# Forty-four one-column clears ahead of VectorE's loop

**Profile.** How to read it: one execution, slowest core, us unless ns; L and a number is a source line. 1 busy time by engine, 2 the same in 40 slices (tenths; PEclk the granted TensorE clock), 3 DMA queues, 4 the chain that set the end, 5 groups by cost and what they waited for, 6 DMA issues and landing times. The chain is left out here.

```text
span 1303.8 us, 30190 instructions
## 1 busy us (share of the span) xinstructions
PE 1027.9 (79%) x8766; PEld 680.0 (52%) x8766; DVE 1108.0 (85%) x2736; ACT 978.6 (75%) x1682; POOL 767.0 (59%) x1515
## 2 busy tenths in 40 slices
PE   6699999797979797979797979899897886335520
PEld 5566666565656564656565656566565563221000
DVE  6799998988989797979797979797979895688864
ACT  8788887888878687868787878787888873304863
POOL 5346776574756565747564646666564664335675
PEclk9899999898989898989898999999898996656555
DMA  4114544242424343434443444343342443938999
GB/s 142 54 60 141 145 139 128 73 134 70 129 91 122 113 120 115 118 118 118 119 118 119 118 119 118 110 115 115 89 136 63 156 138 113 338 144 338 410 419 382
DMA packets 131487, 192.70 MB, mean 148 GB/s; under 512 B 79059, under 2 KB 90291, under 8 KB 131382
## 3 DMA queue, kind: packets, MB, share of 16 engines
q1 hardware_dynamic: 119894, 166.66, 40.5%
q10 hardware_dynamic: 5984, 23.07, 4.3%
q0 software_dynamic: 5504, 1.94, 1.1%
HBM read 69.59 MB, written 101.04 MB: 131 GB/s over the span
## 5 line engine op out<-in xcount | busy, mean ns | idle before, releaser
L1304 DVE SCALAR_TENSOR_TENSOR acc<-xT_all,cw_sb,acc 128x256 f32<-128x256 f32 x768 | 347.9, 512 | 14.7 <-issue 13.6
L562 PE MATMUL WKB<-w_sb,tS 128*128 128x512 f32 x256 | 148.4, 663 | 95.2 <-DVE S L1342 94.3
L862 ACT ACT_TABLE_LOAD x136 | 174.5, 1283 | 4.7 <-POOL ident L1668 2.3
L1766 POOL TENSOR_TENSOR X<-bb 128x64 f32<-128x64 f32 x224 | 88.9, 403 | 146.1 <-DVE bb L1403 146.1
L371 POOL TENSOR_TENSOR AT<-AT,Wm 128x128 f32<-128x128 f32 x210 | 131.5, 626 | 40.6 <-DVE AT L1330 20.6
L1473 DVE SCALAR_TENSOR_TENSOR dif<-thr,st,y_all 128x1024 f32<-128x1024 f32 x64 | 82.7, 1331 | 73.7 <-issue 73.6
L600 PE MATMUL OB<-th_all,AT 128*128 128x512 f32 x256 | 125.7, 614 | 9.8 <-POOL AT L371 6.8
L909 ACT ACTIVATE acc<-xT_all,cb_sb,cw_sb 128x256 f32<-128x256 f32 x256 | 132.5, 597 | 0.6 <-DMA mb_sb<-in_mem_b 0.3
L642 PE MATMUL PR<-shT,w_rk_sb 128*64 128x128 f32 x2048 | 124.4, 274 | 3.1 <-ACT shT L918 3.1
L642 PEld LDWEIGHTS PR<-shT,w_rk_sb 128*64 128x64 f32 x2048 | 112.1, 137 | 27.6 <-issue 24.0
L550 PE MATMUL PR<-xT_all,w_sb 128*128 128x256 f32 x512 | 122.3, 385 | 0.7 <-ACT xT_all L872 0.7
(11 more groups left out here) (281 smaller groups left out, 2574.8 us busy)
## 6 DMA issues: line engine op xcount, KB each, us to landing
xin_all<-in_x SPq DMA_DIRECT2D x32, 1024.0 KB, 6.2
y_ring<-y_all SPq DMA_DIRECT2D x32, 1024.0 KB, 8.5
y_scratch<-y_all SPq DMA_DIRECT2D x32, 1024.0 KB, 10.5
own<-y_scratch SPq DMA_DIRECT2D x5, 2048.0 KB, 17.7
rows<-y_scratch SPq DMA_DIRECT2D x4, 2048.0 KB, 12.7
out<-rows ACTq DMA_DIRECT2D x8, 1024.0 KB, 18.1
out<-own ACTq DMA_DIRECT2D x6, 1024.0 KB, 18.8
RX<-RE SPq DMA_DIRECT2D x128, 32.2 KB, 1.9
```

What stands on the lines that cost most here:

```text
L562: pe.matmul(WK[h][:], tS[b][:, chunk_cols(c)], w1_sb[:, half_cols(h)], start=True, stop=False)
L862: nc.scalar.add_instruction(mybir.InstLoadActFuncSet(name=nc.get_next_instruction_name(), act_func_set_id=which))
L1304: v.scalar_tensor_tensor(acc[:, blk, :], xT[b][:, blk, i:i + T], cw_sb[:, blk, i:i + 1], acc[:, blk, :], ALU.mult, ALU.add).then_inc(e_con ...
L1766: q.tensor_tensor(x_late, b_late, ref, ALU.subtract)
```

**Old kernel.**

| | before |
|---|---|
| median of 3 runs | 1308.8 us (1306.67 to 1310.75) |
| the profiled execution: time, span | 1305.52 us, 1303.8 us |
| VectorE (DVE) busy | 1108.0 us (85%) |
| TensorE (PE) busy | 1027.9 us (79%) |
| ScalarE (ACT) busy | 978.6 us (75%) |
| GpSimd (POOL) busy | 767.0 us (59%) |
| granted TensorE clock, mean | 0.889 |

**Reference program.**

```
shift = silu(causal_depthwise_conv(x, conv_w, conv_b))
rk = shift @ in_proj_w.T;  mg = shift @ mem_gate_w.T + mem_gate_b
u = sigmoid(x @ ch_gate_w0.T @ ch_gate_w1.T + ch_gate_b1) * x
S = exp(g_t) * S + k_t * u_t;  o_t = SCALE * (r_t . S)
y = layernorm(x + o + shift * residual_weight)
tile = argmax of sign scores within the best cluster
delta = spline(y[tile's channels]) * output_scale[tile]
out = layernorm(y + y + scatter(delta))
```

**Patch.** VectorE clears 44 columns of a new tile `spare`, one column with each instruction, right after its first clear. Nothing reads `spare`, and nothing waits for the clears. All that VectorE issues afterwards, its loop included, stands 44 instructions later in its stream.

```diff
@@ -214,6 +214,7 @@
             dif = [sb(f"dif{i}", [P, D]) for i in range(CPG)]
             sg = sb("sg", [P, NB, T], F16)
+            spare = sb("spare", [P, 44])
             key_u = sb("key_u", [P, CPG], U32)
@@ -1218,6 +1219,9 @@
                 v.memset(xT[0][:, :, 0:HIST], 0.0).then_inc(s_cv, 1)
                 dve.wait_ge(s_cv, 1)
 
+                for c in range(44):
+                    v.memset(spare[:, c:c + 1], 0.0)
+
                 def bias_parts():
```

**Estimate beforehand.** The prediction took VectorE to bound the loop, with its idle time at each pass's head paid by the kernel. Removing the second stall gave 1308.8 - 13.6, or 1295.2 us; it predicted 1294 us, range 1275 to 1302 us.

**Outcome.** Faster: a run takes 6.1% less time than it did.

| | before | after |
|---|---|---|
| median | 1307.74 us of 4 runs (1306.15 to 1310.75) | 1228.26 us of 4 runs (1227.37 to 1228.48) |
| ratio, 95% interval | | 0.9388 (0.9369 to 0.9408) |
| the profiled execution: time, span | 1305.52, 1303.8 us | 1228.21, 1226.5 us |
| VectorE busy | 1108.0 us (85%) | 1127.0 us (92%) |
| granted TensorE clock, mean | 0.889 | 0.913 |

The kernel became 79.5 us faster. The busy time of VectorE rose by 19.0 us, so the whole gain is idle time: 195.8 us of its span were idle before (1303.8 less 1108.0), and 99.5 us are now (1226.5 less 1127.0).

A forecast was written before the change was run, and what follows sets the result against it.

The forecast's parts named there:

- the head of each pass binds the kernel: Head of each VectorE pass: idle there, 73.6 us and 13.6 us, is waiting for code, and the kernel pays it.
- the clears cost nothing: Start of VectorE's stream: 44 clears cost at most 78 ns each, 3.4 us, hidden by a 4.3 us transfer wait.
- the head would fall just behind the end of a line: VectorE's loop code: moved by 44, past an estimated 20 to 35 slots, the head lands just behind its block's end.
- the first stall stays: VectorE before the first difference of a pass: the wait for the head's code after the jump back stays, 73.6 us.
- The case in which both stalls go: Head of each VectorE pass: the moved body needs no fetch, 87.2 us go, for 1221.6 us; chance 5 in 100.
- removing the second stall brings 13.6 us: VectorE before the convolution tap: the wait for the next code block goes, and the kernel gains about 13.6 us.
- a line still on its way at the jump: VectorE's jump back: a block still in flight may be part of the first stall; its shrinking could give some 20 us.
- The way to slower: VectorE's return: each waits for one block more, 12 times 4.35 us or 52 us, for 1361 us; slower: 0.07.
- The sum: Whole kernel: 1308.8 us less the second stall's 13.6 us gives 1295.2 us.
- no busy time in the loop changes: VectorE's loop: its busy time was held to stay the same, so the sum has no term for it.

**Why the prediction was right in direction and wrong in size.**

The main cause: the 44 clears moved the code of VectorE's loop. Code is fetched in lines of 128 slots, a slot being the place of one instruction, and the loop's body of 288 slots now touches three lines instead of four. A body of three is not fetched again, and 12 returns no longer wait for code, which had cost 87.2 us of idle time. The kernel without any clears, with the loop merely laid at slot 20 of a block of 256, took 1224.04 us against 1308.18 us of the kernel before, run again beside it; the kernel with the clears behind the loop took 1308.6 us. The sharpest pair had no clears ahead of the loop: the head at slot 96, so that the branch back stands in the last slot of the third line, took 1225.39 us; the head at slot 95 and a body two slots longer, with the branch back in the first slot of the fourth, took 1309.55 us.

**That the head of each pass binds the kernel: right.** The forecast read 87.2 us of VectorE's idle time, ended by nothing the profile shows, as waiting for code after the jump back, and said that the kernel pays it. With it gone, the pass fell from 68.39 to 61.79 us, and TensorE's wait for VectorE's state update from 94.3 to 13.4 us.

**That the clears cost nothing: right.** 44 of them took 1.15 us, and the transfer behind them was waited for 1.0 us less.

**That the head would fall just behind the end of a line: right.** The stretch ahead of that end was put at 20 to 35 slots, from six busy instructions and nine waits between the two stalls; the count gives 11 or 12 slots, and the trace has four busy instructions there, two differences and two products. 44 clears carry the head over the end in either case.

**That the first stall stays: the step that failed.** The forecast took the 73.6 us ahead of the first difference as the price of any return, and let only the 13.6 us of the second stall go, for 1295.2 us. The price isn't that of a return, it is that of a body which touches four lines instead of three; that the line brought ahead then pushes out the body's first one is the likely reason, and was only argued. After the change no return fetched anything: the instruction queue carried 26 packets in the whole kernel instead of 85, and none in the pass from 499 to 561 us. The case in which both stalls go was named, with 1221.6 us, but given 5 in 100, and the range of 1275 to 1302 us shut it out. The forecast never asked how long the body is against what stays held. The third small stall, 3.3 us ahead of the masks, stood in the profile and gives the length of a line once the slots between it and the second are counted (128), and five packets on the instruction queue in one pass, which its DMA view shows, would have told that the body's own code is fetched over and over.

The Trainium skill, page "Runtime: NRT & Kernel Launch", section "Instruction fetch mechanics", says that a taken branch to a target outside the current two-page window forces a fetch. The traces agree that a return can force a fetch: about 6 us of idle at a return before, none after. The page "Advanced Engine Details and Errata" of the Trainium skill, section "ISA Cache", gives 32 KB in two lines of 256 instructions, and says that this can be configured for each engine. For VectorE in these runs the measurement differs from the two lines and decides: packets are of 8.2 KB, and with the head laid at slot 104 the body ends at slot 391 of 512, would fit two lines of 256, and yet took 1306.13 us. Four lines of 8.2 KB come to about the 32 KB; that four are held is the argued part.

**That removing the second stall brings 13.6 us: wrong as well.** With the 44 clears kept and the head laid at slot 104 that stall was gone, a third small one of 3.3 us with it, and the first stayed: the case that was forecast. The kernel took 1306.13 us against 1308.18 us. The first stall grew by 8.6 us in all, and VectorE's wait for TensorE's key scores by 8.9 us. The forecast had also named a line still on its way at the jump as a possible part of the first stall. Before, that line's packet started 4 us ahead of the idle time; with the head at slot 104 it started 3 us into it, so this part came with the place at slot 104 and was not there to be won.

**The way to slower: its price was misread.** One more line awaited at each return was put at 4.35 us. That is the time from the end of the first stall to the end of the second, and only 1.46 us of it were idle; the rest was work.

**The sum.** 73.6, 13.6 and 3.3 us of stalls went, 90.5 us in all, and the kernel gained 79.5 us. The forecast also held that no busy time in the loop changes; VectorE's busy time rose by 19.0 us, and that is the term that was missing. Part of the stalls had been made up for afterwards. Right behind a stall VectorE's instructions were shorter: two differences took 2.48 us before and take 2.68 us after, four taps 1.67 us and 2.46 us, the two products between them 0.48 us and 0.75 us, as this row from before and this one from after show:

```profile
501.68 0.48 DVE L1357 TENSOR_TENSOR gw<-grw,ge 128x128 f32<-128x128 f32 x2
```

```profile
502.25 0.75 DVE L1361 TENSOR_TENSOR gw<-grw,ge 128x128 f32<-128x128 f32 x2
```

These three alone are 1.26 us a pass, or 15 us. Against it stands the wait for the key scores, 6.4 us less.

What stays open: the limit of three lines is measured, but that four are held and that the line brought ahead pushes out the first was only argued, from the number of lines touched and five packets for each return. Why the first stall and the wait for the key scores grew with the head at slot 104 was not tested. What the other engines leave VectorE while it stands, so that its next instructions are shorter, was not tried.

**What to carry to other kernels.**

Where an engine's loop shows idle time "<- issue" ahead of the same first instruction in each pass, and the instruction queue moves far more packets than the program has code, look at where the loop's code lies: count the slots of the body, and lay its head so that the body touches fewer fetch lines, rather than trusting what happens to stand ahead of it. Here slots 20, 95 and 96 gave 1224 to 1225 us and slot 104 gave 1306 us. Two instructions more in the loop, with its head at slot 95, made the kernel 7% slower (1309.55 against 1223.67 us), and 44 ahead of it made it 6% faster. So two versions of a kernel should be compared with their loops laid at the same slot and the lines that each body touches counted.

**What the runs showed of the hardware.**

- VectorE's code came in packets of 8.2 KB, 128 slots; a looped body whose last slot was 383 or less, counted from 0 at the start of the line of its head, was not fetched again at a return, and one that ended at 384, 391 or some 404 was fetched anew in each pass, about five packets each time.
- Such a return cost VectorE 5.6 to 7.3 us of idle time.
- 44 clears of 59 ns each overlapped: the row of them took 1.15 us, 26 ns for one.
- The granted clock of TensorE from 226 to 977 us was 0.95 in the mean while it stood still for some 7 us in each pass, with 0.55 in the stretch right behind (508.40 to 512.00 us), and 1.00 once it did not.
